# A convolution, attention and gated low-rank FFN kernel: last kv chunk by passes, v copies on ScalarE, bias rows summed by DMA, low parts on VectorE

**Profile.** One profiled execution on the slowest core, in us unless ns is written; L12 is line 12 of the kernel. 1 busy time (PEld: TensorE's weight loads), 2 busy tenths in 40 slices (PEclk: granted clock), 3 DMA queues, 4 the chain that ended last, 5 costly groups with the idle time before them and its releaser, 6 DMA issues.

```text
span 257.3 us, 4055 instructions; the slowest of 8 cores (252.9 to 257.3 us)
## 1 busy us (share of the span) xinstructions
PE 230.4 (90%) x1514; PEld 202.3 (79%) x1514; DVE 198.6 (77%) x473; ACT 114.4 (44%) x268; POOL 52.8 (21%) x36
## 2 busy tenths in 40 slices
PE   6699999996999995999999979879897999999990
PEld 5699888886999983778787857647685998989980
DVE  2899999999999989257877879947997858545444
ACT  3344444443534757178979887837110101011000
POOL 0020000000000000600433451662954040220000
PEclk9689999996899999799999999979999999999997
DMA  5986544325544691840221530616000002020022
GB/s 152 301 282 163 152 141 121 118 70 143 164 112 136 161 308 43 257 143 3 93 92 22 169 95 8 247 16 243 0 0 0 4 0 82 3 82 1 3 82 82
DMA packets 9379, 27.59 MB, mean 107 GB/s; under 512 B 1808, under 2 KB 1808, under 8 KB 9360
## 3 DMA queue, kind: packets, MB, share of 16 engines
q1 hardware_dynamic: 9360, 27.33, 34.9%
HBM read 25.23 MB, written 2.10 MB: 106 GB/s over the span
## 4 chain that ended last, share of the span: by engine, by line
DVE 48%; PE 36%; issue 8%; ACT 4%; DMA 2%; SPq 0%; POOL 0%; DVEq 0%; POOLq 0%; ACTq 0%
PE bank L1196 12%; DVE weight_stage L654 10%; PE bank L1108 8%; DVE conv_w_kv L654 8%; DVE x_planes L654 3%; DVE x_split L654 3%; DVE conv_w_q L654 3%; PE bank L1159 3%; PE bank L1122 3%; DMA weight_stage<-in_conv_w_kv 2%; DVE scores_and_probs L654 2%; PE bank L1096 2%; DVE scores_and_probs L752 2%; PE bank L1211 2%; PE bank L1011 2%
## 5 line engine op out<-in xcount | busy, mean ns | idle before, releaser
L1011 PE MATMUL bank<-x_split,conv_w_kv 128*128 128x256 f32 x384 | 55.2, 306 | 8.4 <-ACT conv_w_kv L462 5.2
L1011 PEld LDWEIGHTS bank<-x_split,conv_w_kv 128*128 128x128 f32 x384 | 52.4, 211 | 11.3 <-issue 9.3
L1196 PE MATMUL bank<-ffn_w,x_T 128*128 128x512 f32 (+4 forms) x288 | 53.4, 341 | 0.1
L1196 PEld LDWEIGHTS bank<-ffn_w,x_T 128*128 128x128 f32 x288 | 46.5, 188 | 4.3 <-DVE ffn_w L654 0.3
L654 DVE TENSOR_TENSOR weight_stage<-weight_stage 128x512 f32<-128x512 f32 (+1 forms) x48 | 26.5, 557 | 4.4 <-DMA weight_stage<-in_conv_w_kv 2.3
L536 ACT ACTIVATE scores_and_probs<-scores_and_probs,score_neg_max 128x128 f32<-128x128 f32 x64 | 24.8, 391 | 4.5 <-DVE score_neg_max L757 4.5
L1011 PE MATMUL bank<-x_split,conv_w_q 128*128 128x256 f32 x192 | 23.7, 284 | 0.6 <-DVE conv_w_q L654 0.3
L1011 PEld LDWEIGHTS bank<-x_split,conv_w_q 128*128 128x128 f32 x192 | 23.2, 192 | 1.0 <-DVE conv_w_q L654 0.5
L398 POOL TENSOR_TENSOR ffn_w<-weight_stage,ffn_w 128x1162 fp32r<-128x1162 f32 x6 | 17.5, 2919 | 30.4 <-ACT ffn_w L462 30.4
L462 ACT ACTIVATE x_split<-x_planes 128x1024 fp32r<-128x1024 f32 x8 | 8.5, 1060 | 30.0 <-DVE x_planes L654 30.0
L398 POOL TENSOR_TENSOR wo_split<-weight_stage,wo_split 128x1024 fp32r<-128x1024 f32 x2 | 4.7, 2367 | 82.9 <-DVE wq_split L654 82.9
(11 more groups left out here) (98 smaller groups left out, 376.5 us busy)
## 6 DMA issues: line engine op xcount, KB each, us to landing
weight_stage<-in_conv_w_kv SPq DMA_DIRECT2D x7, 768.0 KB, 5.8
weight_stage<-in_ffn_w SPq DMA_DIRECT2D x8, 581.0 KB, 3.8
weight_stage<-in_conv_w_q SPq DMA_DIRECT2D x8, 384.0 KB, 4.0
x_raw<-in_xT SPq DMA_DIRECT2D x8, 257.0 KB, 6.0
x_tile<-in_x SPq DMA_DIRECT2D x4, 512.0 KB, 5.5
out<-residual_sum SPq DMA_DIRECT2D x8, 256.0 KB, 2.2
weight_stage<-in_wv SPq DMA_DIRECT2D x2, 512.0 KB, 3.9
weight_stage<-in_wk SPq DMA_DIRECT2D x2, 512.0 KB, 3.6
```

The lines of the kernel that those rows point to most:

```text
L1011: last = nc.tensor.matmul(banks[ACC[e][pl // 2]][:, pl % 2 * UQ:(pl % 2 + 1) * UQ], w[:, a, pl, f * P:(f + 1) * P], xs[:, c, b, pl, :], st ...
L1196: mm = nc.tensor.matmul(ps_f[b % 2][n][:, 0:z0 - a0], x1T[:, b % 2, a, kc, :], wf[kc][c][:, a0:z0], start=(kc == 0 and i == 0), stop=(n == ...
```

**Old kernel.**

| | before |
|---|---|
| time, median of 3 | 259.45 us |
| time of the profiled execution | 259.07 us |
| its span on the slowest core (core 7) | 257.3 us |
| granted TensorE clock of the cores, mean | 0.954 to 0.992 of full |
| busy: TensorE / VectorE / ScalarE / GpSimd | 230.4 / 198.6 / 114.4 / 52.8 us |

**Reference program.**

```python
x = conv1d(inputs, conv_w, taps=3, padding="SAME") + conv_b      # 1024 -> 3 * 256 channels
q, k, v = split(x)                                                # each (tokens, 256), in blocks of 128 tokens
qh, kh, vh = q @ wq + bq, k @ wk + bk, v @ wv + bv                # 16 heads of 64
p = softmax(where(causal, (qh / 8) @ kh.T, -1e9))                 # within each block of 128
o = (p @ vh) @ wo + bo
x1 = layernorm(inputs + o @ proj_w + proj_b)
base = x1 @ W_base.T + b_base
gate = softmax(x1 @ W_gate.T); thr = sigmoid(x1 @ W_thr.T + b_thr) / 8
weights = relu(gate - thr); weights /= sum(weights) or 1
moe = einsum(x1 @ A.T, weights, B) * 2                            # 8 experts of rank 16
out = layernorm(x1 + base + moe)
```

**Modification.**

- The last kv chunk of the convolution is multiplied as the others are: piece by piece of the planes, and in each pass by pass over all four groups. In the first chunk of the q sweep, the planes of the bank that is evacuated go first, the other two after the sums have been formed.
- The first four copies of v from PSUM are done by ScalarE, the other four by VectorE. Low parts of wk and wq stand earlier in VectorE's queue; the projections are ordered v0 to v3, k0, v4, q0, v5, then the first scores.
- proj_b is loaded by broadcast into each x tile, and x is added to it by an accumulating DMA that GpSimd issues; GpSimd's own additions are gone.
- The low parts of wo, of proj_w and of the FFN weights that GpSimd formed are formed by VectorE: two, one, one, two (one of them lora_b as before), one and one in the first six steps of attention, the rest behind it.

```diff
-    VECTOR_STEPS = ((), (), (), (("b", 0),), (), ())
-    VECTOR_LATE = (("f", 4), ("f", 6))
+    VECTOR_STEPS = ((("wo", 0), ("wo", 1)), (("f", 0),), (("p", 0),), (("p", 1), ("b", 0)), (("f", 1),), (("f", 2),))
 # sync
-            if n == JOB["wq", 1]:
-                sp.dma_start(pb[:], ins["proj_b"].partition_broadcast(P)).then_inc(pb_loaded, 16)
             if n == JOB["b", 0]:
-                load_tile(0)
+                load_tile_bias(0)
+                load_tile_bias(1)
             if n == JOB["f", 5]:
                 sp.wait_ge(s_done, 2 * HP)
-                load_tile(1)
-                load_tile(2)
+                load_tile_bias(2)
+                load_tile_bias(3)
         sp.wait_ge(o_done, HP)
-        load_tile(BLK - 1)
 # gpsimd
-        def split_lo(n): ...
-        def add_proj_bias(b): ...
+        def add_tile(b):
+            pool.wait_ge(xt_bias_loaded[b], 16)
+            nc.gpsimd.dma_start(xt[b][:], ins["x"][b], accum_op=ALU.add).then_inc(xt_loaded[b], 16)
...
-        for i in range(2):
-            split_lo(JOB["wo", i])
...
+        for b in range(BLK):
+            add_tile(b)
         inverse_root(0, 0)
-        add_proj_bias(3)
-        split_lo(JOB["f", 7])
 # scalar
+        def v_out(g):
+            act.wait_ge(v_done, g + 1)
+            copy(v[:, g, 0:ST], banks[PS_V[g]][:]).then_inc(v_act_ready, 1)
...
+        split_hi(JOB["wk", 0])
+        split_hi(JOB["wk", 1])
         evacuate(4)
-        split_hi(JOB["wk", 0])
+        split_hi(JOB["wq", 0])
         evacuate(5)
-        split_hi(JOB["wk", 1])
+        split_hi(JOB["wq", 1])
+        v_out(0)
         split_c(4)
+        v_out(1)
         split_c(5)
+        v_out(2)
+        v_out(3)
 # vector
+        split_lo(JOB["wk", 0])
+        split_lo(JOB["wk", 1])
         finish_conv(4)
-        split_lo(JOB["wk", 0])
+        split_lo(JOB["wq", 0])
         finish_conv(5)
-        split_lo(JOB["wk", 1])
-        v_out(0)
-        v_out(1)
+        split_lo(JOB["wq", 1])
         split_c(4)
         split_c(5)
-        for i in range(2):
-            split_lo(JOB["wq", i])
-        v_out(2)
-        v_out(3)
...
         heads_out(HP - 2)
+        split_lo(JOB["f", 3])
         probsT_out(HP - 1)
+        split_lo(JOB["f", 4])
         heads_out(HP - 1)
...
-        split_lo(JOB[VECTOR_LATE[0]])
         first_sum(0)
         first_stats(0)
         first_sum(1)
         first_norm(0)
+        split_lo(JOB["f", 5])
         first_sum(2)
         split_xT(0)
-        split_lo(JOB[VECTOR_LATE[1]])
+        split_lo(JOB["f", 6])
+        split_lo(JOB["f", 7])
         first_sum(3)
 # tensor, convolve
-                elif sweep == 0 and c < CC - 1:
+                elif sweep == 0:
...
                         for f in groups:
                             last = products(sweep, c, f, run, PASSES[2:3])
+                            if c == CC - 1 and run[0] == 2:
+                                last.then_inc(acc_done, 1)
-                elif sweep == 0:
-                    pe.wait_ge(x_lo, NTH[c] + 1)
-                    pe.wait_ge(lo_done[n], 1)
-                    for f in groups[0:2]:
-                        products(sweep, c, f, PLANE_ORDER[0:2])
+                elif sweep == 1 and c == 0:
                     wait_chunk(sweep, c)
                     for f in groups:
-                        last = products(sweep, c, f, PLANE_ORDER[2 if f < 2 else 0:])
-                        last.then_inc(acc_done, 1)
+                        pe.wait_ge(evac, f + 1)
+                        products(sweep, c, f, PLANE_ORDER[2:4])
+                    for f in groups:
+                        pe.wait_ge(y_ready, f + 1)
+                        last = products(sweep, c, f, PLANE_ORDER[0:2])
 # tensor, attention
-        project_qk(0, ...)
+        for kc in range(KC):
+            pe.wait_ge(lo_done[JOB["wk", kc]], 1)
+        pe.wait_ge(v_act_ready, 2)
+        project_one(0, wk, cs_k, ps_kt)
         project_v(4)
-        pe.wait_ge(v_ready, 4)
+        for kc in range(KC):
+            pe.wait_ge(lo_done[JOB["wq", kc]], 1)
+        pe.wait_ge(c_lo, 6)
+        pe.wait_ge(v_act_ready, 3)
+        project_one(0, wq, cs_q, ps_qt)
+        project_v(5)
+        pe.wait_ge(v_act_ready, 4)
         make_scores(0)
-        project_qk(1, (((k_ready, 1),), ((q_ready, 1),)))
-        project_v(5)
+        project_qk(1, (k_ready, 1), (q_ready, 1))
```

More of the change, by code:

```diff
@@ L154, in emit @@
     F_EARLY = 3
-    xt_late = [at(f"x_tile{i}", [P, DM], F32, o) for i, o in ((1, B_XS + 57344), (2, B_XS + 61440), (3, B_XS + 40960))]
+    xt_late = [at(f"x_tile{i}", [P, DM], F32, o) for i, o in ((2, B_XS + 57344), (3, B_XS + 61440))]
     ys = at("attn_out_split", [P, 2, KC, ST], F32R, B_XS + 32768)
@@ L168, in emit @@
     ident, mask = small("identity", P), small("causal_mask", P)
-    xt = [small("x_tile0", DM)] + xt_late
-    pb, bv = small("proj_b_rows", DM), small("v_bias", HP)
+    xt = [small("x_tile0", DM), small("x_tile1", DM)] + xt_late
+    bv = small("v_bias", HP)
     conv_b, bq, bk, bo = small("conv_bias", 3 * KC), small("q_bias", HP), small("k_bias", HP), small("o_bias", KC)
@@ L225, in emit @@
     conv_b_loaded, bias_loaded, bb_loaded = sem("conv_b_loaded"), sem("bias_loaded"), sem("base_b_loaded")
-    pb_loaded = sem("proj_b_loaded")
     zeroed, masks = sem("zeroed"), sem("masks_ready")
-    v_done, v_ready = sem("v_done"), sem("v_ready")
+    v_done, v_ready, v_act_ready = sem("v_done"), sem("v_ready"), sem("v_ready_by_scalar")
     qk_done, q_ready, k_ready = sem("qk_done"), sem("q_ready"), sem("k_ready")
@@ L234, in emit @@
     y_done, ys_hi, ys_lo = sem("attn_out_done"), sem("attn_out_hi"), sem("attn_out_lo")
+    xt_bias_loaded = [sem(f"x_tile_bias_loaded{i}") for i in range(BLK)]
     xt_loaded = [sem(f"x_tile_loaded{i}") for i in range(BLK)]
-    xb_ready = sem("x_plus_bias_ready")
     proj_done, res1_ready, x1_ready, x1b_ready = sem("proj_done"), sem("res1_ready"), sem("x1_ready"), sem("x1b_ready")
@@ L323, in emit @@
     SCALAR_STEPS = ((("f", 0),), (("p", 0),), (("p", 1), ("b", 0)), (("f", 1),), (("f", 2),), ())
-    VECTOR_STEPS = ((), (), (), (("b", 0),), (), ())
-    VECTOR_LATE = (("f", 4), ("f", 6))
-    VECTOR_JOBS = [job for step in VECTOR_STEPS for job in step] + list(VECTOR_LATE)
+    VECTOR_STEPS = ((("wo", 0), ("wo", 1)), (("f", 0),), (("p", 0),), (("p", 1), ("b", 0)), (("f", 1),), (("f", 2),))
     block = ctx.enter_context(nc.Block())
@@ L349, in load_job, with load_tile_bias @@
             sp.dma_start(dst, ins["lora_b"] if kind == "b" else ins[src][i]).then_inc(stage_loaded[slot], 16)
-        def load_tile(b):
-            sp.dma_start(xt[b][:], ins["x"][b]).then_inc(xt_loaded[b], 16)
+        def load_tile_bias(b):
+            sp.dma_start(xt[b][:], ins["proj_b"].partition_broadcast(P)).then_inc(xt_bias_loaded[b], 16)
         load_x(0)
@@ L430, in _ @@
                                 pattern=[[-1, P]], channel_multiplier=1).then_inc(masks, 1)
-        pool.wait_ge(lo_done[JOB["wq", 1]], 1)
-        for i in range(2):
-            split_lo(JOB["wo", i])
[L434 to L443, removed]
+        for b in range(BLK):
+            add_tile(b)
         inverse_root(0, 0)
-        add_proj_bias(3)
-        split_lo(JOB["f", 7])
         pool.wait_ge(bb_loaded, 16)
@@ L602, in _ @@
         split_hi(JOB["wv", 1])
+        split_hi(JOB["wk", 0])
+        split_hi(JOB["wk", 1])
         evacuate(4)
-        split_hi(JOB["wk", 0])
+        split_hi(JOB["wq", 0])
         evacuate(5)
-        split_hi(JOB["wk", 1])
+        split_hi(JOB["wq", 1])
+        v_out(0)
         split_c(4)
+        v_out(1)
         split_c(5)
-        for n in range(JOB["wq", 0], JOB["wo", 1] + 1):
-            split_hi(n)
+        v_out(2)
+        v_out(3)
+        split_hi(JOB["wo", 0])
+        split_hi(JOB["wo", 1])
         act.wait_ge(bias_loaded, 16 * 5)
@@ L742, in v_out @@
             dve.wait_ge(v_done, g + 1)
-            cols = slice(g // BLK * ST, (g // BLK + 1) * ST)
-            nc.vector.tensor_copy(v[:, g % BLK, cols], banks[PS_V[g]][:]).then_inc(v_ready, 1)
+            nc.vector.tensor_copy(v[:, g % BLK, ST:HE], banks[PS_V[g]][:]).then_inc(v_ready, 1)
         def mask_half(s, h):
@@ L790, in first_sum @@
         def first_sum(b):
-            dve.wait_ge(xb_ready, b + 1)
+            dve.wait_ge(xt_loaded[b], 16)
             for h in range(2):
@@ L1080, in convolve @@
                     for f in groups:
-                        if c == 0:
-                            pe.wait_ge(y_ready, f + 1)
                         last = products(sweep, c, f, PLANE_ORDER)
@@ L1090, in project_v @@
             b, cols = g % BLK, slice(g // BLK * ST, (g // BLK + 1) * ST)
-            if g >= 4:
-                pe.wait_ge(v_ready, max(g, 1) if g > 4 else 1)
+            if g == 4:
+                pe.wait_ge(v_act_ready, 1)
+            elif g > 4:
+                pe.wait_ge(v_ready, g - 4)
             i = 0
```

(34 more changed lines are left out.)

**Outcome.** Run time went down by 3.7%.

The changed kernel takes 249.88 us (median of 4, 249.29 to 250.37) against 259.6 us before (the three runs of the first table and one more): ratio 0.9627, 95% interval 0.9599 to 0.9654, so 9.7 us or 3.7% faster. In some executions (one of 273.76 us of the kernel before, later) four cores show a lower granted clock and take some per cent longer; ratios are formed without such executions.

The account below looks back on a forecast made before the run. VectorE was taken to bound the kernel where the change acts first, mostly TensorE in attention. Gains 3.5 + 2.3 - 1 + 1.2 = 6.0 us gave 253.4 us, range 250.8 to 257.2.

Parts of the forecast that it names:

- Last kv chunk by passes: Convolution's last kv chunk: fills TensorE's 2.87 us idle, but nothing booked, as VectorE is busy through the whole q sweep.
- Start of attention: First projections: waits of 2.44 and 0.53 us go, up to another 1 us may come back; 3.5 us gain taken.
- GpSimd's work gone in attention: Attention: without GpSimd's additions and subtractions, a stretched VectorE product and TensorE's 2.04 us wait go; 2.3 us gain.
- Low parts on VectorE: Attention: ten more low parts, near 1.3 us each, mostly fit VectorE's gaps; 1 us charged for those delaying TensorE.
- After attention: First normalisation saves 1.6 us, one split nearly the same, against one or two more splits: 1.2 us net gain.
- The strongest way to the other side: Attention: low parts delay TensorE and accumulating loads slow VectorE, near 265 us; slower by over 2% had chance 0.04.

**Why the forecast had the direction right and the size wrong.**

The main cause of the 9.7 us is that GpSimd's additions of proj_b to x are gone. With the start of attention changed but GpSimd's arithmetic kept, the kernel took 256.43 us; with the additions gone too, and every low part still on the engine where it was before, it took 248.98 us. That is 7.4 us (6.5 to 7.9 us between single runs), and VectorE's same 469 instructions fell from 197.5 to 189.6 us of busy time. (The second of these kernels also has the new product order of the last kv chunk, which is worth nothing: with the old order put back alone, the changed kernel took 249.74 us against 249.88 us.) The start of attention gave 3.3 us, and moving the low parts to VectorE cost 0.9 us.

- **Last kv chunk by passes, nothing booked: right.** VectorE is busy without a break there and TensorE follows it; the 2.88 us gap came back with the old order and the time did not change.
- **Start of attention, 3.5 us: right.** The forecast counted TensorE's waits of 2.44 and 0.53 us and slow products behind them. Changed alone the start gave 3.3 us (259.76 us in the runs beside it, to 256.43 us). Both waits went; a shorter one came, 0.74 us for ScalarE's copy of k ahead of the third k projection. On the slowest core the six products of the q projection took 2.24 us instead of 1.52 us behind its wait; TensorE had stood for 2.44 us, and the granted clock over the ten microseconds from 103 us was 0.83 of the full 2.4 GHz on that core, against 1.00 on six others. From the first v to the third k projection two cores took 20.0 us, the rest about 18.5 us, and all of them 15.9 us after the change.
- **GpSimd's work gone in attention, 2.3 us: the step that failed.** The gain was sized by one stretched product of VectorE's and one wait of TensorE's of 2.04 us behind it, with a little added. Two products in a row were stretched there, not one: the wait stood behind the second, of 2.64 us, which followed the one of 2.48 us and is shown below. Above all, the additions cost at more places. Without them, between the kernel of 256.43 us and that of 248.98 us, the slowest core (0 in both) saved 1.4 us in the middle of attention, up to the eighth k projection (37.9 to 36.5 us), 4.9 us from there to the first product with proj_w (26.2 to 21.3 us) and 1.8 us from there to the first gate (19.9 to 18.0 us). That is 8.1 us, of which stretches that no edit touched, ahead and behind, took 0.8 us back. So in attention 6.3 us came where 2.3 us were booked. The middle was not in the sum at all; the timeline of the kernel before, slowest core:

```profile
147.56 2.39 POOL L407 TENSOR_TENSOR x_tile<-x_tile,proj_b_rows 128x1024 f32<-128x1024 f32 x1
148.50 1.48 DVE L757 TENSOR_SCALAR score_neg_max<-score_max 128x4 f32<-128x4 f32 x1
149.89 0.68 DVE L775 COPY probs_T<-bank 128x512 f32<-128x512 f32 x1
150.62 1.65 PE L1108 MATMUL bank<-conv_k,wk_split 128*128 128x512 f32 x6 [1.44 <-DVE probs_T L775]
```

  An instruction on four columns lasts 1.3 us longer than by itself, until an addition ends, and TensorE waits 1.44 us for the copy behind it. At the end of attention the products after the wait were slow as well. Same kernel, same core, then the kernel with x by DMA and low parts on GpSimd:

```profile
166.29 2.64 DVE L654 TENSOR_TENSOR scores_and_probs<-scores_and_probs,prob_inv_sum 128x512 f32<-128x512 f32 x1
168.98 1.11 PE L1134 MATMUL bank<-identity,scores_and_probs 128*128 128x128 f32 x4 [2.04 <-DVE scores_and_probs L654]
169.75 2.06 PE L1159 MATMUL bank<-heads_out,wo_split 128*128 128x512 f32 x4
```

```profile
160.86 1.04 PE L1132 MATMUL bank<-identity,scores_and_probs 128*128 128x128 f32 x8
161.65 1.17 PE L1158 MATMUL bank<-heads_out,wo_split 128*128 128x512 f32 x4
```

  Four products took 2.06 against 1.17 us. The granted clock was 0.87 on this core from 163 to 175.8 us, so part of that stretch ran at the 1.2 GHz level, and TensorE had stood for 2.04 us just ahead of the slow products; without the additions it was 1.00 there. So a collision on VectorE cost TensorE's wait and, on some cores, slow products behind it. It also hit the cores unequally (22.6 to 26.1 us for the same work), and the time is that of the slowest.
- **Low parts on VectorE, 1 us charged: right in size.** They cost 0.9 us (248.98 to 249.88 us). One low part ahead of one copy was more than all of it: with two low parts put one place later the kernel took 248.49 us. Of these two only the first had held TensorE, by 1.17 us in the timeline; the instruction behind the second waited for ScalarE. The forecast feared that many would hold TensorE; one did.
- **After attention, 1.2 us: low.** 1.9 us came, and it needed no low part to move: with them back on GpSimd the stretch took 18.0 us, as in the changed kernel. There the first norm was still held (2.71 us against 2.41 us before); what shrank was a low part of VectorE's own, from 3.48 to 1.36 us. Before, GpSimd came to its addition of b_base just ahead of it, behind an addition of proj_b and a low part:

```profile
184.74 3.16 POOL L398 TENSOR_TENSOR ffn_w<-weight_stage,ffn_w 128x1162 fp32r<-128x1162 f32 x1
...
187.85 2.40 POOL L419 TENSOR_TENSOR x_plus_bias<-x_tile,base_b_rows 128x1024 f32<-128x1024 f32 x1
187.99 3.48 DVE L654 TENSOR_TENSOR ffn_w<-weight_stage,ffn_w 128x1162 fp32r<-128x1162 f32 x1
```

  So an addition also cost by what it delayed in GpSimd's queue. This belongs to the failed step too.
- **The strongest way to the other side** had the accumulating loads slow VectorE as arithmetic did. They did not: VectorE's sixteen normalisations all took 0.69 us in the changed kernel, one of them beside GpSimd's issue of such a load.

The block itself was shown by giving GpSimd idle subtractions in the changed kernel: 258.96 us, 9.1 us back, with nobody waiting for a result of them. In the runs the instructions of VectorE that were stretched to the end of GpSimd's are the normalisations (0.69 to 3.05 us), the low parts (1.36 to 3.48 us) and the scalings by a constant or per row (0.17 to 2.15 us, 0.80 to 2.41 us), all on SBUF alone. Those that read PSUM kept their 0.68 and 0.75 us, and so did, though on SBUF alone, the statistics of the layer norm (0.64 us) and the reciprocals (0.17 us). The Trainium skill states the rule, in "SBUF — State Buffer", section "Who interferes with whom": the second pair of VectorE's SBUF ports is GpSimd's only one and an exclusive lock; a VectorE instruction with two SBUF inputs contends with a GpSimd instruction that reads SBUF, one in a two-port mode (`tensor_scalar` can enter one) contends with GpSimd, and whoever comes second "fully blocks"; one with at most one SBUF input outside those modes does not contend. By that rule the trace agrees, with the numbers just given; which mode an instruction ran in no trace here shows.

**What to carry to other kernels.**

Where GpSimd and VectorE run arithmetic at once, price GpSimd's work by whole instructions of it, 2.4 to 2.7 us each here, put in front of the instructions of VectorE that it can hold, however short, where TensorE waits for them; list every stretched instruction in the trace, on every core, instead of taking one, and those that are not stretched too. Move that work where it meets nobody (here into the loads, with an accumulating DMA), but not all of it: the low parts, which met little that TensorE waited for, were better left on GpSimd by 0.9 us. Some is left even in the changed kernel: GpSimd's addition of b_base still makes one VectorE instruction on eight columns take 1.07 us in the first block, against 0.29 us in the others. And read every core, since such collisions and the clock falls behind them hit cores unequally and the slowest sets the time.

**What the runs showed of the hardware that was not expected.**

- A VectorE instruction on 128x4 elements, 0.17 us by itself, took 0.89, 1.48 and 2.15 us beside GpSimd's arithmetic, each until about the end of a low part or an addition: the delay is set by what is left of GpSimd's instruction, not by the size of VectorE's.
- GpSimd is held up as well: a low part of 128x1162 took 2.65 us by itself and up to 3.23 us beside VectorE.
- Adding x to a loaded tile by DMA (512 KB) took 7.5 us from issue to landing in the changed kernel (6.6 to 8.5 us in the runs of its variants), against 5.5 us for a plain load of x before, with 0.9 us of GpSimd per issue.
- After a TensorE wait of 2.45 us the next six products took 1.6 us on six cores and 2.2 and 2.7 us on the two others of the same execution, at a granted clock of 1.00 and about 0.84 over the ten microseconds from 103 us. With only GpSimd's work changed, the start of attention took the longer time (20.0 to 20.1 us) on all eight.
